# A message-passing kernel: packed tiles with a list of tile-bin pieces in place of padded bins, and a table built around the sort

### What is the reference?

```python
def _rgcn_layer(x, src, dst, edge_type, W, Wl):
    n = x.shape[0]
    r = W.shape[0]
    xw = jnp.einsum('nd,rdh->rnh', x, W)
    msg = xw[edge_type, src]
    key = dst.astype(jnp.int32) * r + edge_type
    cnt = jax.ops.segment_sum(jnp.ones(key.shape, x.dtype), key, num_segments=n * r)
    norm = 1.0 / jnp.maximum(cnt[key], 1.0)
    agg = jax.ops.segment_sum(msg * norm[:, None], dst, num_segments=n)
    out = agg + x @ Wl
    return jax.nn.relu(out)
...
h = _rgcn_layer(x, src, dst, edge_type, W1, Wl1)
h = _rgcn_layer(h, src, dst, edge_type, W2, Wl2)
```

### Which lines change?

The edges are no longer padded to bins: the sorted list is cut into 1,616 packed tiles, of which some hold edges of two bins. A plan made on the chip lists 1,664 pieces (tile, bin); TensorE multiplies one piece after the other, in groups of eight, with the ring slot and the bin read from the plan, and VectorE makes one one-hot for each piece. GpSimd gathers through a ring of 64 tiles in place of 16, with unrolled code and indices read in place (ScalarE no longer copies them), and waits for a planned count of groups before it fills a slot again. SyncE confirms the landed tiles. The bin counts are gone. Of the first table, 12 halves are multiplied ahead of the sort's first turn (32 before), 46 one at each turn, and 40 behind the sort (20 before). The one-off products of the attention weights move ahead of the sort's turns, the loads of the second sort's edges to another queue, and the load of the step numbers behind the first layer's sums.

```diff
+NT1 = 1616
+NK1 = 208
+NI1 = GB * NK1
+PIECES = NI1 // 4
...
-        BEFORE = 32
+        BEFORE = 12
...
-        def load_half(act, l, i, h):
-
-            wait(act, used[h], i + l * NJ)
-            nc.scalar.copy(idxr[:, h * HALF:(h + 1) * HALF], idx1[:, bass.ds(i * U + h * HALF, HALF)]).then_inc(ready[h], 1)
...
+        def halves_by(m):
+
+            return BEFORE + m
+
+        def gather_messages(pool, l):
+            for n in range(NT1 // GB):
+
+                wait(pool, tiles_in[l], (n + 1) * GB - U)
+                if n == RB // GB:
+                    pool.wait_ge(piece_plan_ready, 1)
+                if n >= RB // GB:
+                    need = nc.values_load_multi_w_load_instructions(
+                        at_need1[0:1, n - RB // GB:n - RB // GB + 1], engines=[pool.engine], min_val=1, max_val=NK1)[1]
+                    pool.wait_ge(groups_summed[l], need[0])
+                wait(pool, pool_ticks, l * (NT1 // GB) + n)
+                nc.gpsimd.tensor_tensor(tick[:, 0:1], tick[:, 1:2], tick[:, 2:3], ALU.add).then_inc(pool_ticks, 1)
+                for t in range(n * GB, n * GB + GB):
+                    nc.gpsimd.indirect_dma_start(
+                        ring[:, t % RB * D:t % RB * D + D], None, table, bass.IndirectOffsetOnAxis(ap=idx1[:, t:t + 1], axis=0),
+                    ).then_inc(slot[t % U], 16)
+
...
-        def gather_rows(pool, l):
-            @passes(pool, NJ)
-            def _(i):
-                for h in range(2):
-                    wait(pool, ready[h], i + (GATHERED[l] + 1))
-                    wait(pool, pool_ticks, i * 2 + (h + 2 * GATHERED[l]))
-                    nc.gpsimd.tensor_tensor(tick[:, 0:1], tick[:, 1:2], tick[:, 2:3], ALU.add).then_inc(pool_ticks, 1)
-                    for k in range(h * HALF, (h + 1) * HALF):
-                        nc.gpsimd.indirect_dma_start(
-                            payr[:, k, 0:D], None, table, bass.IndirectOffsetOnAxis(ap=idxr[:, k:k + 1], axis=0),
-                        ).then_inc(slot[k], 16)
...
-        def sum_half(pe, l, i, h):
-            wait(pe, weighed[h], i + (l * NJ + 1))
-            at = tile_values(pe, binrow, i, h, NB - 1)
-            for k in range(h * HALF, (h + 1) * HALF):
-                wait(pe, slot[k], i * 16 + 16 * (GATHERED[l] + 1))
-                ins = pe.matmul(ps[:, bass.ds(at[k - h * HALF] * D, D)], ohr[:, k, :], payr[:, k, 0:D],
...
+        def confirm_tiles(sp, l, n):
             @passes(sp, n // U)
             def _(i):
+                for k in range(U):
+
+                    sp.wait_ge(slot[k], i * 16 + 16 * (GATHERED[l] + 1)).then_inc(tiles_in[l], 1)
+
+        def weigh_group(dve, l, j, h):
+            wait(dve, groups_summed[l], j - 1)
+            for k in range(GB):
+                ins = nc.vector.tensor_scalar(ohr[:, h * GB + k, :], iota, rel[:, bass.ds(j * GB + k, 1)],
+                                              weight[:, bass.ds(j * GB + k, 1)], ALU.is_equal, ALU.mult)
+            ins.then_inc(weighed[l], 1)
+
+        def sum_group(pe, l, j, h):
+            bins = batch_values(pe, at_bin1, j, (NB - 1) * D)
+            slots = batch_values(pe, at_slot1, j, (RB - 1) * D)
+            landed = nc.values_load_multi_w_load_instructions(
+                at_landed1[0:1, bass.ds(j, 1)], engines=[pe.engine], min_val=1, max_val=NT1)[1]
+            wait(pe, weighed[l], j + 1)
+            pe.wait_ge(tiles_in[l], landed[0])
+            for k in range(GB):
+                ins = pe.matmul(ps[:, bass.ds(bins[k], D)], ohr[:, h * GB + k, :], ring[:, bass.ds(slots[k], D)],
                                 start=False, stop=False, skip_group_check=True)
+            ins.then_inc(groups_summed[l], 1)
...
+        def holding1(c):
+
+            return range(max(c * PIECES - NB + 1, 0) // P, min(c * PIECES + PIECES - 1, NT1 - 1) // P + 1)
...
-            def count_bin(b, before):
-
-                wait(dve, v, b + before)
-                V.tensor_scalar(in_bin, bin_of, iotab[:, bass.ds(b, 1)], 0.0, ALU.is_equal, ALU.add,
-                                accum_out=small[:, 0, bass.ds(b, 1)]).then_inc(v, 1)
...
-            @passes(dve, NB + 1)
-            def _(b):
-                count_bin(b, before)
-            links[0] += NB + 1
-            dve.wait_ge(v, links[0])
...
-            place_tiles()
...
+            node = work_a
+            link(V.tensor_scalar(node, highs, -2.0, -3841.0, ALU.mult, ALU.add))
+            link(V.scalar_tensor_tensor(node, highs, 0.0, node, ALU.is_lt, ALU.mult))
+            link(V.scalar_tensor_tensor(node, highs, float(LOW), node, ALU.add, ALU.add))
+            V.tensor_copy(first_ends, r3(node)[:, :, 0]).then_inc(first_nodes_ready, 1)
...
+            firsts1, last_tile1, steps1 = (small[0:NB, k, 0:1] for k in (4, 5, 6))
+            dve.wait_ge(run_ends_ready, 1)
+            dve.wait_ge(first_nodes_spread, 16)
+            link(V.tensor_scalar(rows_y[0:NB, :], near1[0:NB, :], next_bin[0:NB, :], 0.0, ALU.is_lt, ALU.add, accum_out=firsts1))
+            link(V.tensor_scalar(last_tile1, firsts1, -1.0, 0.0, ALU.add, ALU.max))
+            link(V.tensor_tensor(steps1, last_tile1, lane[0:NB, :], ALU.add))
+            V.tensor_scalar(need_mask1[0:NB, :], tile_no[0:NB, GB - 1:NT1:GB], last_tile1, None, ALU.is_ge)
+            V.tensor_scalar(piece_mask[0:NB, :], tile_no[0:NB, :], steps1, None, ALU.is_ge).then_inc(piece_masks_ready, 1)
...
+            link(V.tensor_copy(weight_parts[0], rows_x))
+            link(V.tensor_tensor(cols_x, rows_x, weight_parts[0], ALU.subtract))
+            link(V.tensor_copy(weight_parts[1], cols_x))
+            V.tensor_tensor(weight_parts[2], cols_x, weight_parts[1], ALU.subtract).then_inc(weights_split, 1)
...
+            dve.wait_ge(pieces_counted, 1)
+            link(V.scalar_tensor_tensor(at_need1, bank(0)[0:1, 0:NT1 // GB], GB - 2.0, tile_no[0:1, 0:NT1:GB], ALU.add, ALU.add))
+            link(V.tensor_scalar(at_need1, at_need1, 3, None, ALU.arith_shift_right))
+            link(V.tensor_scalar(at_need1, at_need1, 1.0, None, ALU.add))
+
+            def take_nodes(c):
+
+                dve.wait_ge(piece_choice_used, chosen_by(c))
+                V.tensor_tensor(rel[:, c * PIECES:(c + 1) * PIECES], chosen_nodes(c), piece_bin[c % 2], ALU.subtract).then_inc(pieces_taken, 1)
+            made = 0
+            for c in range(4):
+                dve.wait_ge(pieces_counted, c + 2)
+                cols, tiles = slice(c * PIECES, (c + 1) * PIECES), piece_tile[c % 2]
+                link(V.scalar_tensor_tensor(tiles, tile_no[:, cols], 1.0, counted(c), ALU.add, ALU.subtract))
+                V.tensor_scalar(piece_bin[c % 2], counted(c), float(P), None, ALU.mult)
+                V.tensor_scalar(at_bin1[:, cols], counted(c)[0:1, :], float(D), -float(D), ALU.mult, ALU.add)
+                V.tensor_scalar(at_slot1[:, cols], tiles[64:65, :], RB - 1, 6, ALU.bitwise_and, ALU.logical_shift_left)
+                V.tensor_scalar(at_landed1[:, c * PIECES // GB:(c + 1) * PIECES // GB], tiles[64:65, GB - 1:PIECES:GB], 1.0, None, ALU.add)
+                for h in holding1(c):
+                    wait(dve, piece_choice_used, made - 3)
+                    V.tensor_scalar(piece_choice[made % 4], tiles, lane, float(P * h), ALU.subtract, ALU.is_equal).then_inc(piece_choice_made, 1)
+                    made += 1
+                if c:
+                    take_nodes(c - 1)
+            take_nodes(3)
+            dve.wait_ge(pieces_taken, 4).then_inc(piece_plan_ready, 1)
+            dve.wait_ge(piece_weights_taken, 4)
...
+                empty(act, 0, xs, halves_by(m), halves_by(m + 1))
+            n = halves_by(WEIGHTS)
...
+            multiply(pe, 0, 0, BEFORE)
...
+                multiply(pe, 0, halves_by(m), halves_by(m + 1))
+            n = halves_by(WEIGHTS)
...
+            multiply(pe, 0, n + 8, 2 * NB)
+
+            for c in range(TB):
+                pe.wait_ge(bank_emptied[c], emptied(0, 1))
+            pe.wait_ge(piece_masks_ready, 1)
+
+            def count_pieces(c):
+                pe.matmul(counted(c), onesb[0:NB, :], piece_mask[0:NB, c * PIECES:(c + 1) * PIECES],
+                          start=True, stop=True).then_inc(pieces_counted, 1)
+            pe.matmul(bank(0, NT1 // GB), onesb[0:NB, :], need_mask1[0:NB, :], start=True, stop=True).then_inc(pieces_counted, 1)
+            pe.wait_ge(weights_split, 1)
+            for c in range(3):
+                count_pieces(c)
+            made = 0
+            for c in range(4):
+                if c == 2:
+                    pe.wait_ge(pieces_taken, 1)
+                    count_pieces(3)
+                wait(pe, pieces_taken, c - 1)
+                wait(pe, piece_weights_taken, c - 1)
+                for h in holding1(c):
+                    pe.wait_ge(piece_choice_made, made + 1)
+                    first, last = h == holding1(c)[0], h == holding1(c)[-1]
+                    for k in range(2):
```

(134 more changed lines are left out.)

174 lines of the change are left out of this document (47 added, 127 removed).

### What does the profiler show before the change?

The page is one execution under the profiler, slowest core; times in us unless marked ns, Lnnn a source line. Parts: engine busy times, 40 slices in busy tenths (PEclk is TensorE's granted clock), DMA queues, the critical chain, the costliest instruction groups (busy, mean ns, idle before and its releaser), DMA issues. The chain is left out here.

```text
span 7661.1 us, 84930 instructions
## 1 busy us (share of the span) xinstructions
PE 4370.1 (57%) x18634; PEld 3348.9 (44%) x18635; DVE 3346.0 (44%) x10556; ACT 987.8 (13%) x2474; POOL 5051.4 (66%) x5585
## 2 busy tenths in 40 slices
PE   5765455555555559655555555553555555555555
PEld 3433344444333335433333333342555555555555
DVE  8894444455322223322222222223555555555555
ACT  4532000000000016100000000000111111111112
POOL 0004777777777750577777777773777777777772
PEclk8766555555555559655555555555555555555556
DMA  6324111111111149311111111116111111111112
GB/s 212 162 117 139 23 26 26 26 25 26 25 26 26 26 76 375 137 26 26 26 26 26 26 26 26 26 26 31 29 28 29 29 28 29 28 28 28 29 28 18
DMA packets 242317, 402.16 MB, mean 52 GB/s; under 512 B 134665, under 2 KB 136279, under 8 KB 216925
## 3 DMA queue, kind: packets, MB, share of 16 engines
q0 software_dynamic: 158720, 170.37, 13.3%
q1 hardware_dynamic: 82344, 225.26, 8.4%
q10 hardware_dynamic: 948, 3.44, 0.1%
HBM read 186.22 MB, written 212.51 MB: 52 GB/s over the span
## 5 line engine op out<-in xcount | busy, mean ns | idle before, releaser
L554 POOL DMA_INDIRECT ring<-message_table,idxr x3328 | 3229.6, 970 | 950.5 <-issue 786.6
L563 PE MATMUL ps<-ring,ohr 128*128 128x64 f32 x6656 | 2237.9, 444 | 1953.3 <-DMA ring<-message_table,idxr 1930.3
L563 PEld LDWEIGHTS ps<-ring,ohr 128*128 128x128 f32 x6656 | 1659.0, 312 | 2535.1 <-issue 2531.9
L576 DVE TENSOR_SCALAR ohr<-cst,arena 128x128 f32<-128x128 f32 x3328 | 891.2, 352 | 2946.7 <-PE ps L563 2946.4
L1507 POOL DMA_INDIRECT ring<-node_rows,wbuf x1632 | 1665.5, 1021 | 465.7 <-issue 396.2
L1453 PE MATMUL ps<-ring,ohr 128*128 x4032 | 925.2, 421 | 93.9 <-DVE ohr L1192 93.9
L1453 PEld LDWEIGHTS ps<-ring,ohr 128*128 128x128 f32 x4032 | 878.9, 330 | 163.0 <-issue 163.0
L1444 PE MATMUL ps<-identb,wbuf 128*16 128x128 bf16 x2016 | 257.2, 309 | 881.1 <-DVE wbuf L1184 881.1
L552 POOL TENSOR_TENSOR tick<-tick 1x1 f32<-1x1 f32 x416 | 76.1, 183 | 957.7 <-DMA message_table<-arena 950.6
L1220 DVE TENSOR_TENSOR arena<-arena,ps 128x65 f32 x2016 | 449.2, 223 | 521.5 <-issue 245.9
L538 ACT COPY idxr<-arena 128x8 int32<-128x8 int32 (+1 forms) x416 | 81.9, 197 | 4041.7 <-PE ps L563 4041.7
(11 more groups left out here) (221 smaller groups left out, 1776.9 us busy)
## 6 DMA issues: line engine op xcount, KB each, us to landing
message_table<-arena SPq DMA_DIRECT2D x74, 1056.0 KB, 4.0
message_table<-arena SPq DMA_DIRECT2D x74, 1024.0 KB, 3.9
ring<-message_table,idxr POOLq DMA_INDIRECT x3328, 2.4
ring<-node_rows,wbuf POOLq DMA_INDIRECT x1632, 2.5
message_table<-x2w SPq DMA_DIRECT2D x24, 1056.0 KB, 5.1
message_table<-ohr SPq DMA_DIRECT2D x24, 1024.0 KB, 5.3
wbuf<-in_L_gnn_W SPq DMA_DIRECT2D x4, 1040.0 KB, 10.2
node_rows<-x2w SPq DMA_DIRECT2D x1, 1788.5 KB, 24.0
```

The source lines that it names most:

```text
L554: nc.gpsimd.indirect_dma_start(payr[:, k, 0:D], None, table, bass.IndirectOffsetOnAxis(ap=idxr[:, k:k + 1], axis=0),).then_inc(slot[k], 16)
L563: ins = pe.matmul(ps[:, bass.ds(at[k - h * HALF] * D, D)], ohr[:, k, :], payr[:, k, 0:D], start=False, stop=False, skip_group_check=True)
L576: ins = nc.vector.tensor_scalar(ohr[:, k, :], iota, lo_f[:, bass.ds(i * U + k, 1)], norm[:, bass.ds(i * U + k, 1)], ALU.is_equal, ALU.mult)
```

### How long did it take before?

| what | us |
|---|---|
| time, median of 3 (lowest, highest) | 7664.33 (7658.7, 7666.49) |
| the profiled execution's own time | 7663.32 |
| its span | 7661.1 |
| GpSimd busy | 5051.4 (66%) |
| TensorE matmul busy | 4370.1 (57%) |
| VectorE busy | 3346.0 (44%) |
| ScalarE busy | 987.8 (13%) |

### Faster or slower?

Run time went down by 1.5%.

The kernel after takes 7549.72 us, the median of four runs (7533.01 to 7554.12); the kernel before, on the same chip, 7661.93 us (7658.70 to 7666.49). The ratio is 0.9849, with a 95% interval of 0.9832 to 0.9866: 112 us less.

What follows compares the result with a forecast made beforehand. GpSimd's issue of gathers was taken to bound both layers: 7664 - 62 - 60 - 40 + 12 = about 7514, plus 8 for stalls, gave 7522 us, range 7470 to 7580; faster 0.89, same 0.03, slower 0.08.

Steps and rivals of the forecast that it cites:

- two charges of the forecast, 12 and 8 us: Added costs: 12 us at both layers' ends, where groups of eight wait for their last tile; 8 us for stalls around the plan.
- 48 x 1.257 = 60 us: Second layer's gathers: 48 fewer tiles at the rate read from the trace before, 1.257 us a tile, save 60 us.
- the deeper ring: GpSimd's gathers: idle time before them is issue, not a full ring, so a deeper ring alone brings nothing.
- The earlier first gather: Start: the sort ends about 110 us sooner, 20 more halves behind it cost 70 us, so the start moves forward about 40.
- forecast about 110: Sort before the first gather: without the bin counts, 97.3 us and 9.2 us of gaps, it ends about 110 us sooner.
- the forecast's 3.5 us each: First table's halves behind the sort: 12 matmul records a half, 185 records in 50 us, taken as about 3.5 us a half.
- 48 x 1.288 = 62 us: First layer's gathers: 48 fewer tiles at the rate read from the trace before, 1.288 us a tile, save 62 us.
- The prediction's main rival: Both layers: unrolled gathers run at the attention stage's 1.346 us a tile, 4350 us against 4235, about 7750 us; slower given 0.08.
- the sentence against it: Against the rival: GpSimd idles 0.255 us per record in all three stretches; the extra is in the records, beside a busier VectorE.
- The plan of (tile, bin) pieces stayed hidden: First layer's start: the plan, some 85 products, takes at most about 52 us, behind 64 tiles gathered without it in 82 us.

### Why was the prediction right, and where it wasn't?

The forecast was 7522 us, 7470 to 7580, faster; measured are 7549.7 us. The direction and the range held, but the gain is 112 us and not 142, and one term was wrong by fifty. That the sum still came within 28 us is partly luck: two charges of the forecast, 12 and 8 us, did not come.

The main cause of the outcome is the one foreseen: GpSimd's issue of gathers bounds both layers, so fewer gathers and an earlier first gather save time (51.4 and 12.2 us in the two layers, 43.3 us at the start). The clearest term is the second layer, where 48 fewer tiles were to give 48 x 1.257 = 60 us; its gathers took 51.4 us less (2092.8 to 2041.4). The missing 9 us are in the rate, 1.263 against 1.258 us a tile, with 6 us more of delayed gathers and ticks. No run separated the fewer tiles from the deeper ring and the unrolled code, but a rate that did not fall leaves these nothing to have gained.

The earlier first gather was sized at 40 us and came out at 43.3 (651.8 to 608.5). The sort ended at 433.3 us in place of 545.4, 112 us sooner (forecast about 110). Behind it the 40 halves of the table took 164 us (at the forecast's 3.5 us each they would be 140) and the 20 of before 95 us (70); the two errors cancel, and the difference is 69 us against 70. The 3.5 itself does not follow from the rows it was drawn from: 12 of 185 records in 50 us are 3.2 us; the halves measured 3.4 and 3.5 where they ran undisturbed. With 32 halves ahead of the sort, as before, and all else as after, the first gather came at 606.8 us: moving halves behind the sort is neutral. The gain goes with the bin counts that VectorE no longer makes: in the kernel before TensorE's halves stood still for them from 93.3 to 139.2 us, 46 us. No run put the counts back.

The step that failed is the first layer's 48 x 1.288 = 62 us. It took one tile's rate from the trace and carried it over; the gathers became 12.2 us shorter only, since the rate itself rose from 1.304 to 1.336 us a tile. That rate isn't GpSimd's alone. It holds the hold-ups by the second sort, whose minima and maxima run on VectorE in this layer, in bursts, one behind each group that VectorE weighs. How long a gather beside a burst is held up (its delay, what it takes over 0.95 us) depends on where in a gather the burst begins. Before, nearly all bursts began about 0.33 us into a gather and cost 58.5 us; after, TensorE makes the eight products of a group in a row once all have landed (3.67 us, where one product took 0.68), the bursts begin at 0.85 us in the median, and the same sort costs 105.1 us. The chip bore it out in both kernels. Two needless one-hots ahead of each burst in the kernel before, with none of the change in it, moved the bursts to 0.84 us and lengthened that layer's gathers by 34 us (7690.0 against 7660.6 us in all). Three in the kernel after moved them to 0.49 us and shortened the gathers by 23 us (7512.5 us in all), and five, which spread them over the gather, gave 7 us, about what two traces of the same code differ by. Over all six traces the delay per us of sort is (7 more bursts began later)

```
burst begins, us into a gather   0-0.2   0.2-0.4   0.4-0.6   0.6-0.8   0.8-1.0   1.0-1.2
bursts                              25       159        83        68       202       116
delay, us per us of sort          0.34      0.13      0.17      0.20      0.26      0.31
```

From 0.8 to 1.0 us it is 0.26 both in the two traces with the old gathers and in the four with the new, so there the gather's own form makes no difference. The traces show when a gather is held up, not which of its accesses waits. The page "SBUF — State Buffer" of the Trainium skill, section "SBUF: two separate sides", would have it that VectorE's second input and GpSimd's read of SBUF exclude each other for the length of an instruction. That most of the delay falls on gathers beside the sort's instructions fits (58.5 of 69.2 us before and 105.1 of 115.3 after, over 1,700 us of that layer); the sort's own instructions took the same 401 and 399 us, so the traces show GpSimd waiting and not VectorE. The runs say no more about the mechanism.

The prediction's main rival, that unrolled gathers run as slowly as the attention layer's (7750 us), did not come: in the second layer, where no sort runs, they went at 1.263 us a tile against 1.346. Its grain of truth was in the sentence against it, that the extra time is in the records, beside a busier VectorE. That was read as a property of the attention layer, not as a cost that the first layer already paid and that the change could raise.

The 12 us for groups that wait for their last tile did not show: from the last gather of a layer to the next stage's first tick the times fell, 299.3 to 294.3 and 107.9 to 101.7 us, a gain of 11 us in place of a cost of 12. The plan of (tile, bin) pieces stayed hidden, as foreseen: TensorE's first sum of the first layer began at 633.4 us, and GpSimd's 65th gather, the first that needs the plan, at 699.9. GpSimd waited for it nowhere, so the 8 us added for stalls had no object. These two misses, 31 us together, hid most of the 50 us that the first layer fell short; the untouched attention layer, 11 us longer in this execution, took some of it back.

### What carries over to other kernels?

A rate read from a trace belongs to the timing it was measured in: where another engine's bursts hold up the bounding one, look at where in its period they begin, before and after, and not only at how long they are. A change that regroups the work of one loop (here products that wait for a whole group) can give up an alignment with another loop that nobody had planned, so it is worth moving the burst by a known piece of needless work to see what it is worth. And work moved off one end of a stage that all engines pass through comes back at the other: 20 halves of the table cost 68 us ahead of the sort and 69 behind it.

### What did the runs show that was not expected?

Extra work made a kernel faster: three needless one-hots of 0.27 us for each group of the sort took the first layer's gathers from 2158.2 to 2134.9 us, while two in the kernel before cost 34 us there. A single gather that met a pair of minimum and maximum already under way took 1.83 us instead of 0.94. The executions of after spread over 21 us, those of the kernel before over 8 us in the same comparison and with three extra one-hots over 2 us; what makes the spread was not tested.
